# Half of layer 1's keys turned between the layers, and copied by the scalar engine inside layer 1

## The chip, the cores and the metric

The kernel runs on the 8 cores of one Trainium2 chip. Each core takes one of the 8 sequences through the whole model, with its own copy of the weights; the cores do not talk to each other. The metric is the device time of one execution in microseconds, that of the slowest core.

## What is computed

A sequence of 256 tokens of width 128 goes through two gated layers against a context of 256 tokens. Cut to what matters:

```python
x = x + tanh(g_xattn[0]) * causal_attention(layernorm(x), ctx, ctx)          # 16 heads of width 8
x = x + tanh(g_ffn[0])   * fp8_linear(layernorm(x), W8, scale, bias)
x = x + tanh(g_xattn[1]) * attention(layernorm(x) @ wq, ctx @ wk, ctx @ wv, + relative bias) @ wo
x = x + tanh(g_ffn[1])   * mixture_of_experts(layernorm(x), 8 experts, top 2)
```

The second attention is layer 1 here. Its keys `ctx @ wk` do not depend on layer 0, so they can be made at any time before layer 1 reads them. Its bias is applied by multiplying the exponentials of the scores with a table of exponentials of the bias.

## The kernel before, in words

One program per core, with five instruction streams (TensorE PE, VectorE DVE, ScalarE ACT, GpSimd POOL, SyncE SP), each worked off in the order in which it is written and tied to the others by semaphores. The order inside a layer comes from a table of numbers (`order_of_layer0`, `order_of_layer1`): every step has a number, the sorted list is walked by each engine, and an engine does what it owns of each step.

Queries and keys are split into three bf16 parts and stacked in slots, so that a head takes 64 rows. PE turns them in four **pieces** of four heads (`turn_piece`, four 128x128 transposes into one bank of PSUM); ACT or DVE then copies a turned piece to SBUF. Queries of layer 1 go to `qA`, keys to `kS`; a piece of keys takes two copies of 64 rows x 512. Heads 0 to 3 are in piece 0, heads 12 to 15 in piece 3.

Layer 1 for each head h has these steps:

- **first** (`first_pass`, L968): two products of queries and keys into one of three banks (pS0, pS1, pX1), of which DVE takes the negated row maximum (L716). A bank is filled again when DVE has read it.
- **max** and **stack**, once for two heads: PE turns the queries with their maxima (L989), ACT copies them to `qB` (L352).
- **second** (`second_pass`, L999 and L1001): two products of keys with `qB` into pE0 or pE1, of which ACT takes the exponential (L365). The maximum is subtracted in the product.
- **bias**: the product of a head's exponentials with the bias table, by DVE for the heads in `DVE_HEADS` (2, 5, 8, 10, 12, 14, 15; L846) and by POOL for the other nine (L572).
- **values** (L1030), once for four heads, then turns back, reciprocals, `wo`.

In PE's stream first of head 6 stands behind second of head 0, since the table gives them 6 and 5.6.

**Between the layers** PE folds the layer norm's centring into layer 1's weights (L1122 to L1129) in banks pS0, pS1, pE0, pE1, which ACT copies out (`wqc`, `wgc`, `w1c`, `w3c`), then computes the values (L1053). DVE meanwhile ends layer 0: it divides by the sums (L730, L733), adds the residual (L768), takes the statistics and rounds the rows to FP8 (L776 to L797, tile `qz`). PE turns `qz` (L1140), ACT copies it, PE multiplies with the FP8 weights (L1146), DVE adds (L808) and takes statistics, POOL takes the root (L521), and DVE and ACT split layer 1's queries (L814 to L826). Where PE has nothing to do it multiplies a blank tile with itself (`keep_warm`, L1075); the results are read by nobody.

All four pieces of layer 1's keys are turned at the end of layer 0: pieces 0 and 1 into pS0 and pS1, pieces 2 and 3 into pE0 and pE1. ACT copies them there, eight copies in a row, ahead of the weight copies in its stream. PE waits for all eight (`K1s`) before layer 1.

Of the kernel before, what the change touches and what calls it, by code (L numbers as in the profile page):

```python
# [28 lines left out]
HG = 4  # L29
# [29 lines left out]
def order_of_layer0():  # L59

    at = {("table turn",): -9.0, ("table",): -8.5, ("distances",): 0.2, ("write",): 0.25, ("k1",): -4.8, ("k1 out",): -4.7}
    for i in range(PIECES):
        at["K", i] = -8.0 + 0.1 * i
        at["Q", i] = (-5.0, -4.9, 0.5, 3.2)[i]
        at["Q out", i] = (-4.95, 0.5, 2.1, 6.2)[i]
        for k in range(2):
            at["K out", i, k] = (-7.0 + k, -4.9 + 0.05 * k, 0.3 + 0.1 * k, 6.5 + 1.0 * k)[i]
    at["q high", 0], at["q high", 1], at["gates",] = -7.05, -6.4, 2.6
    at["k1 high",], at["v0",], at["k1 rest",], at["k1 middle",], at["k1 low",] = 8.2, 7.0, 12.1, 12.3, 12.6
    for n in range(UNITS0):  # L70
        at["first", n] = n
    for p in range(NP):
        at["max", p] = max(last_unit(p) + 3.05, 1.5 * p + 4.05)
        at["stack", p] = at["max", p] - 0.55
        for h in (2 * p, 2 * p + 1):
            at["second", h] = at["max", p] + min(1.05 + 0.5 * p, 2.05) + 0.75 * (h % 2)
            at["mask", h] = at["second", h] + 0.5
    for g in range(NG):
        for kb in range(NT):
            at["values", g, kb] = at["second", HG * g + HG - 1] + LAG[g] + 0.5 * kb  # L80
        at["out", g] = at["values", g, 1] + 0.6
    for g in range(NG):

        at["turn", g] = at["second", H - 1] + 0.3 + 0.01 * g if g < EARLY else at["values", NG - 1, 1] + 0.3 + 0.01 * g
    at["heads", 0], at["heads", 1] = at["out", NG - 1] - 0.01, at["out", NG - 1] + 0.5
    for i in range(PIECES):
        at["K1", i] = (17.36, 17.37, 19.1, 19.11)[i]
        for k in range(2):
            at["K1 out", i, k] = 18.4 + 0.1 * i + 0.05 * k
    for i in range(DECODE_STEPS):  # L90
        at["decode", i] = UNITS0 + 0.5 * i
    return sorted(at, key=at.get)


def order_of_layer1():

    at = {}
    for i in range(PIECES):
        at["Q", i] = (-1.0, -0.9, -0.8, 1.5)[i]
        at["Q out", i] = (-0.7, -0.6, -0.5, 2.5)[i]  # L100
    for h in range(H):
        at["first", h] = h
    for p in range(NP):
        at["max", p] = 2 * p + 1 + 3.05
        at["stack", p] = at["max", p] + 0.5
        for h in (2 * p, 2 * p + 1):
            at["second", h] = at["max", p] + min(1.55 + 0.5 * p, 2.3) + h % 2
            at["bias", h] = at["second", h] + 0.8
    for g in range(NG):
        for kb in range(NT):  # L110
            at["values", g, kb] = at["second", HG * g + HG - 1] + 4.6 + 0.5 * kb
        at["out", g] = at["values", g, 1] + 0.6
    for g in range(NG):

        at["turn", g] = at["second", H - 1] + 0.3 + 0.01 * g if g < EARLY else at["values", NG - 1, 1] + 0.3 + 0.01 * g
    at["heads", 0], at["heads", 1] = at["out", NG - 1] - 0.01, at["out", NG - 1] + 0.5
    return sorted(at, key=at.get)
# [29 lines left out]
def gated_two_layer_kernel(nc, x, ctx_n, ctx_t, g_x, g_f, w8, w8s, b8, wq, wk, wv, wo, rel, wg, w1, w3,  # L147
# [7 lines left out]
    with ExitStack() as ctx:  # L155
# [147 lines left out]
        def key_piece(layer, i, k):  # L303
            return kS[layer][rows_of(k), 4 * i + k:4 * i + 4:2, :]
# [45 lines left out]
        def _(act):  # L350
            def copy(dst, src, sem):
                nc.scalar.activation(dst, src, ACT.Copy).then_inc(sems[sem], 1)  # L352
# [40 lines left out]
            act.wait_ge(sems["rmax"], TOTAL["rmax"])  # L393
            nc.scalar.activation(tabT[:, :], relT[:, :], ACT.Exp, bias=rmax[:, 0:1]).then_inc(sems["tabT"], 1)

            for item in ORDER0:
                common(0, item)
                if item[0] == "K out" and item[1] != 1:
                    act.wait_ge(sems["K0t"], item[1] + 1)
                    copy(key_piece(0, *item[1:]), keys_turned(keys_bank(item[1])[0], item[2]), "K0a")  # L400
                elif item[0] == "q high":
                    query_copies(0, item[1])
                elif item[0] == "k1 out":
                    act.wait_ge(sems["k1p"], 1)
                    copy(k1f[:, :, :].rearrange("p c d -> p (c d)"), pS[1][:, 0:S], "k1c")
                elif item[0] == "k1 high":
                    copy(slots(kx[1], K_HIGH), repeated(by_head(k1f), 3), "k1hi")
                elif item[0] == "v0":
                    copy(vals[0][:, :, :, 0:DH], ctxn[:, :, :].rearrange("p c (h e) -> p c h e", h=H), "v0c")
                elif item[0] == "gates":  # L410
                    act.wait_ge(sems["ldgates"], TOTAL["ldgates"])
                    nc.scalar.activation(tg[:, :], g_s[:, :], ACT.Tanh).then_inc(sems["tg"], 1)
                elif item[0] == "table":
                    act.wait_ge(sems["tabTt"], TOTAL["tabTt"])
                    copy(tab[:, :], pS[1][0:NBUCKETS, 0:H], "tab")
                elif item[0] == "write":
                    act.wait_ge(sems["distp"], TOTAL["distp"])
                    copy(dist[:, :], pX[1][0:H, :], "dist")
                elif item[0] == "K1 out":
                    i, k = item[1:]  # L420
                    act.wait_ge(sems["K1t"], i + 1)
                    if i == 0:
                        act.wait_ge(sems["blank1"], TOTAL["blank1"])
                    copy(key_piece(1, i, k), keys_turned((pS + pE)[i if i < 2 else i + 1], k), "K1s")

# [26 lines left out]

            for item in ORDER1:
                common(1, item)


            act.wait_ge(sems["atT"], 1)
# [460 lines left out]
        def _(pe):  # L920
# [30 lines left out]
            def first_pass(layer, n):  # L951
# [5 lines left out]
                if layer == 0 and n % 3 == 0:  # L957
                    copied, k = keys_copied(n // 3)
                    pe.wait_ge(sems[copied], k)
                    copied, k = queries_copied(0, n // 3)  # L960
                    pe.wait_ge(sems[copied], k)
                if layer and n % HG == 0:
                    copied, k = queries_copied(1, n // HG)
                    pe.wait_ge(sems[copied], k)
# [116 lines left out]
            for item in ORDER0:  # L1081
# [23 lines left out]
                elif item[0] == "K1":  # L1105
                    i = item[1]
                    if i == 0:
                        pe.wait_ge(sems["k1low"], TOTAL["k1low"])
                    take(("S", i) if i < 2 else ("E", i - 2), "K1s", 2 * (i + 1))
                    turn_piece((pS + pE)[i if i < 2 else i + 1], kx[1], key_row, i, "K1t")  # L1110
                elif item[0] == "distances":
                    take("X1", "dist", 1)
                    pe.wait_ge(sems["ldonehot"], TOTAL["ldonehot"])
# [41 lines left out]
                take(("S", c), "q1parts", c + 4)  # L1155
                mm(pS[c][:, 0:D], x2T[:, c * P:(c + 1) * P], wqc[:, :], start=True, stop=True).then_inc(sems["q1p"], 1)

            keep_warm(pE[1], 16)
            pe.wait_ge(sems["K1s"], TOTAL["K1s"])
            for item in ORDER1:  # L1160
                common(1, item)

# [85 lines left out]
```

## Time and profile before

| | |
|---|---|
| median of 3 runs | 78.7 us (78.64 to 79.27) |
| the profiled execution, its own time | 78.53 us |
| its span, slowest core (3) | 76.8 us (cores 75.8 to 76.8) |
| granted TensorE clock, each core | 1.0 |
| busy share of the span | PE 83%, DVE 83%, ACT 60%, POOL 49% |
| chain that ended last, by engine | PE 39%, DVE 28%, ACT 19% |
| its costliest lines | ACT kS L352 9%, DVE probs L846 9%, DVE qx L716 8% |

The span is from the first to the last instruction of a core; 1.73 us of the profiled execution's time lie around it. Shares of busy time are over the whole span and mix stages with different limits: layer 0 until about 27 us, the stretch between the layers until about 40, layer 1's attention until about 62, the experts after that. An instruction's duration in a row can overlap that of its neighbour on the same engine, so that the distance between two starts is often shorter than the duration. Times of rows are microseconds from the span's start on core 3.

### The profile page before, as it was taken

To read this page: it belongs to the slowest core of one execution; us is meant where nothing else is said; L and a number is where in the kernel's file an instruction comes from. 1 tells how busy PE (TensorE), PEld (TensorE's weight loads), DVE (VectorE), ACT (ScalarE), POOL (GpSimd) and SP (SyncE) were. 2 spreads that over 40 slices of the span, in tenths; PEclk is the share of its full clock that TensorE was granted. 3 is DMA by queue.
4 is the path that set the end of the run, shared out by engine and by line. 5 is a ranking of instruction groups with operands and counts; after the bars stand their busy time and mean duration, and the time that the engine had idled before them with its cause. 6 is when DMAs were issued, how large, how long until landed. Compare 5 with 4: busy or idle time off the path is not lost.

```text
span 76.8 us, 1565 instructions; the slowest of 8 cores (75.8 to 76.8 us)
## 1 busy us (share of the span) xinstructions
PE 63.8 (83%) x518; PEld 36.2 (47%) x518; DVE 64.0 (83%) x179; ACT 46.1 (60%) x104; POOL 37.4 (49%) x66
## 2 busy tenths in 40 slices
PE   2995899996898989999978789596976779999970
PEld 1323673763744457354766265333241358343460
DVE  5577996999999836997596999999999756899980
ACT  3434833859967799986356478668892011395800
POOL 6928880023459580340300039999996000639900
DMA  0650698129999999600000000000000000000002
GB/s 0 175 141 2 149 227 243 48 51 149 109 223 226 248 198 261 199 0 0 0 0 0 9 0 4 0 0 0 0 0 0 0 9 0 0 0 0 0 4 68
DMA packets 6728, 5.27 MB, mean 69 GB/s; under 512 B 1040, under 2 KB 6672, under 8 KB 6720
## 3 DMA queue, kind: packets, MB, share of 16 engines
q1 hardware_dynamic: 6448, 5.04, 29.5%
q10 hardware_dynamic: 272, 0.13, 0.6%
q8 instruction: 4, 0.07, 0.3%
q14 instruction: 4, 0.03, 0.2%
HBM read 5.01 MB, written 0.16 MB: 67 GB/s over the span
## 4 chain that ended last, share of the span: by engine, by line
PE 39%; DVE 28%; ACT 19%; issue 4%; DMA 4%; POOL 2%; ACTq 0%; DVEq 0%; POOLq 0%
ACT kS L352 9%; DVE probs L846 9%; DVE qx L716 8%; PE pO L1030 6%; ACT probs L365 6%; DMA ctxn<-ctx_n 4%; PE pS L1190 4%; PE pE L999 3%; PE pO L1198 3%; PE pX L1190 2%; PE pE L1190 2%; POOL rs L521 2%; DVE xn L626 2%; PE pE L1129 1%; PE pS L968 1%
## 5 line engine op out<-in xcount | busy, mean ns | idle before, releaser
L365 ACT ACTIVATE probs<-pE 128x384 f32<-128x384 f32 (+1 forms) x32 | 16.9, 551 | 5.7 <-PE pE L1001 2.8
L572 POOL TENSOR_TENSOR probs<-probs,ebias 128x512 f32<-128x512 f32 x9 | 13.3, 1505 | 7.2 <-ACT probs L365 7.1
L716 DVE TENSOR_REDUCE qx<-pS 128x2 bf16<-128x512 f32 (+1 forms) x19 | 12.8, 690 | 1.2 <-PE pS L979 0.6
L553 POOL TENSOR_SCALAR_AFFINE_SELECT probs<-probs 128x256 f32<-128x256 f32 x16 | 6.7, 430 | 9.8 <-ACT probs L365 9.4
L999 PE MATMUL pE<-qB,kS 128*128 128x256 bf16 x32 | 8.5, 276 | 1.5 <-ACT probs L365 1.1
L1030 PE MATMUL pO<-probs,vals 128*9 128x256 f32 (+1 forms) x128 | 8.3, 354 | 1.5 <-DVE probs L846 1.2
L846 DVE TENSOR_TENSOR probs<-probs,ebias 128x512 f32<-128x512 f32 x7 | 8.7, 1266 | 0.0
L521 POOL TENSOR_TENSOR rs<-rs,minus_half 128x2 f32<-128x2 f32 x3 | 2.2, 722 | 8.5 <-DVE rs L618 8.5
L716 DVE TENSOR_REDUCE qx<-pX 128x2 bf16<-128x512 f32 x9 | 6.2, 688 | 0.0
L999 PEld LDWEIGHTS pE<-qB,kS 128*128 128x128 bf16 x32 | 3.1, 96 | 5.9 <-ACT probs L365 3.6
L1079 PE MATMUL pS<-blank 128*128 128x512 bf16 x12 | 4.2, 523 | 1.4 <-POOL blank L497 1.4
L989 PE MATMUL pX<-idb,qx 128*128 128x128 bf16 x32 | 4.4, 220 | 0.8 <-ACT qB L352 0.5
L968 PE MATMUL pS<-kS,qA 128*128 128x256 bf16 x22 | 4.1, 275 | 1.2 <-DVE qx L716 1.1
L1030 PEld LDWEIGHTS pO<-probs,vals 128*9 128x9 f32 x128 | 2.4, 89 | 4.7 <-issue 3.8
L1001 PE MATMUL pE<-qB,kS 128*128 128x256 bf16 x16 | 4.4, 272 | 0.0
L521 POOL TENSOR_TENSOR rh<-rh,minus_half 128x2 f32<-128x2 f32 x1 | 0.7, 689 | 7.1 <-DVE rh L621 7.1
L469 ACT ACTIVATE th<-pS,rh 128x512 f32<-128x512 f32 x3 | 2.1, 690 | 3.4 <-POOL rh L521 2.4
L989 PEld LDWEIGHTS pX<-idb,qx 128*128 128x128 bf16 x32 | 2.6, 97 | 2.4 <-ACT qB L352 1.6
L352 ACT ACTIVATE qB<-pX 128x256 bf16<-128x256 bf16 x8 | 3.1, 387 | 0.9 <-PE pX L989 0.9
L352 ACT ACTIVATE kS<-pE 64x512 bf16<-64x512 bf16 x6 | 3.5, 590 | 0.1
L1075 PE MATMUL pE<-blank 128*128 128x256 bf16 x26 | 3.5, 272 | 0.0
L721 DVE COPY o<-pO 128x256 f32<-128x256 f32 x6 | 2.5, 419 | 1.1 <-PE pO L1030 0.9
(224 smaller groups left out, 160.7 us busy)
## 6 DMA issues: line engine op xcount, KB each, us to landing
ebias<-bias_by_distance SPq DMA_DIRECT2D x4, 768.0 KB, 12.9
w_s<-w SPq DMA_DIRECT2D x2, 512.0 KB, 6.7
ctxn<-ctx_n ACTq DMA_DIRECT2D x1, 128.0 KB, 3.4
x_s<-x SPq DMA_DIRECT2D x1, 128.0 KB, 2.8
ctxt<-ctx_t SPq DMA_DIRECT2D x1, 128.0 KB, 3.4
out<-y SPq DMA_DIRECT2D x2, 64.0 KB, 1.6
wk_s<-wk SPq DMA_DIRECT2D x1, 64.0 KB, 3.2
wv_s<-wv SPq DMA_DIRECT2D x1, 64.0 KB, 3.0
```

The lines of the kernel that those rows point to most:

```text
L352: nc.scalar.activation(dst, src, ACT.Copy).then_inc(sems[sem], 1)
L365: nc.scalar.activation(probs[layer][:, g % PB, j, :], pE[h % 2][:, 0:n], ACT.Exp, scale=1.0 if layer else SCALE).then_inc(sems[f"exp{layer ...
L521: pool.tensor_tensor(r[:, :], r[:, :], minus_half[:, :], ALU.pow).then_inc(sems[f"rstd{i}"], 1)
L553: pool.affine_select(out=pu, in_=pu, compare_op=ALU.is_ge, fill=0.0, base=0, pattern=[[0, NT], [1, P]], channel_multiplier=-1).then_inc(se ...
L572: pool.tensor_tensor(pu, pu, bias_of(h), ALU.mult).then_inc(sems["pmp1"], 1)
L716: v.tensor_reduce(dst, pS[n % 3][:, :].rearrange("p (n k) -> p n k", k=width), AX.X, ALU.max, negate=True).then_inc(sems[f"max{layer}"], 1)
L846: v.tensor_tensor(pu, pu, bias_of(h), ALU.mult).then_inc(sems["pmv1"], 1)
L968: last = mm(dst[:, c * S:(c + 1) * S], q[:, c * P:(c + 1) * P], k, start=True, stop=True)
L989: last = tr(dst[:, c * P:(c + 1) * P], qx[layer][:, n:n + 2, :, :].rearrange("p h s e -> p (h s e)"), idb[:, :])
L999: mm(dst[:, 0:S], k[:, 0:P], q, start=True, stop=True)
L1030: last = mm(dst, vals[layer][:, kb, HG * g + j, :], src, start=(kb == 0), stop=(kb == NT - 1), skip_group_check=True)
L1190: mm(bank[:, :], x3T[:, c * P:(c + 1) * P], w[:, cols], start=True, stop=True).then_inc(sems[sem], 1)
```

## The change

Pieces 2 and 3 of layer 1's keys are no longer turned at the end of layer 0. PE turns them behind the query products (L1156) into pO0 and pO1, in place of 8 of the 16 blank products there. Their four copies move from ACT's stream at the end of layer 0 into layer 1's order, two at 0.6 and 0.7, two at 2.6 and 2.7. PE's wait for the keys before layer 1 asks for the first four copies alone; first of heads 8 and 12 wait for the others.

```diff
     at["heads", 0], at["heads", 1] = at["out", NG - 1] - 0.01, at["out", NG - 1] + 0.5
-    for i in range(PIECES):
-        at["K1", i] = (17.36, 17.37, 19.1, 19.11)[i]
+    for i in range(2):
+        at["K1", i] = (17.36, 17.37)[i]
...
 def order_of_layer1():
 
     at = {}
+    for i in (2, 3):
+        for k in range(2):
+            at["K1 out", i, k] = 2.0 * i - 3.4 + 0.1 * k
...
+            def late_keys(i, k):
+                act.wait_ge(sems["K1t"], i + 1)
+                if i == 0:
+                    act.wait_ge(sems["blank1"], TOTAL["blank1"])
+                copy(key_piece(1, i, k), keys_turned((pS + pO)[i if i < 2 else i + 1], k), "K1s")
...
             for item in ORDER1:
                 common(1, item)
+                if item[0] == "K1 out":
+                    late_keys(*item[1:])
...
+                if layer and n in (2 * HG, 3 * HG):
+                    pe.wait_ge(sems["K1s"], 2 * (n // HG + 1))
...
-                    take(("S", i) if i < 2 else ("E", i - 2), "K1s", 2 * (i + 1))
-                    turn_piece((pS + pE)[i if i < 2 else i + 1], kx[1], key_row, i, "K1t")
+                    take(("S", i), "K1s", 2 * (i + 1))
+                    turn_piece(pS[i], kx[1], key_row, i, "K1t")
...
-            keep_warm(pE[1], 16)
-            pe.wait_ge(sems["K1s"], TOTAL["K1s"])
+            for i in (2, 3):
+                take(("O", i - 2), "K1s", 2 * (i + 1))
+                turn_piece(pO[i - 2], kx[1], key_row, i, "K1t")
+            keep_warm(pE[1], 8)
+            pe.wait_ge(sems["K1s"], 4)
             for item in ORDER1:
                 common(1, item)
```

How the table's numbers come out, on the two engines concerned. First ACT at the start of layer 1: `qA1` are the turned queries, `qB1` a stack with its maxima, `probs1` the exponentials, `kS1` the keys. Before:

```order
L352 ACTIVATE qA1<-pE1 128x512 [waits Q1t]
L352 ACTIVATE qA1<-pX0 128x512 [waits Q1t]
L352 ACTIVATE qA1<-pE0 128x512 [waits Q1t]
L352 ACTIVATE qB1<-pX0 128x256 [waits B1t]
L365 ACTIVATE probs1<-pE0 128x512 [waits st1]
L352 ACTIVATE qB1<-pX0 128x256 [waits B1t]
L365 ACTIVATE probs1<-pE1 128x512 [waits st1]
L365 ACTIVATE probs1<-pE0 128x512 [waits st1]
```

And with the change, where lines from L352 on stand 3 further down:

```order
L355 ACTIVATE qA1<-pE1 128x512 [waits Q1t]
L355 ACTIVATE qA1<-pX0 128x512 [waits Q1t]
L355 ACTIVATE kS1<-pO0 64x2x256 [waits K1t] x2
L355 ACTIVATE qA1<-pE0 128x512 [waits Q1t]
L355 ACTIVATE kS1<-pO1 64x2x256 [waits K1t] x2
L355 ACTIVATE qB1<-pX0 128x256 [waits B1t]
L368 ACTIVATE probs1<-pE0 128x512 [waits st1]
L355 ACTIVATE qB1<-pX0 128x256 [waits B1t]
```

All four copies of keys stand ahead of the first stack with its maxima and of the first exponential.

Then PE with the change, from the query products to the first second pass; L977 is first, L998 max, L1008 and L1010 second (L968, L989, L999 and L1001 before):

```order
L1165 MATMUL pS1<-wqc,x2T 128x128 [waits wcc,x2c]
L944 MATMUL pO0<-idb,kx1 128x128 [waits x2]
L944 MATMUL pO0<-idb,kx1 128x128 x3
L944 MATMUL pO1<-idb,kx1 128x128 [waits x2]
L944 MATMUL pO1<-idb,kx1 128x128 x3
L1084 MATMUL pE1<-blank 128x256 x8
L944 MATMUL pE0<-idb,qx1 128x128 [waits q1low,v1c,q1dup,K1s]
```

```order
L998 MATMUL pX0<-idb,qx1 128x128 [waits max1,Q1a]
L998 MATMUL pX0<-idb,qx1 128x128
L977 MATMUL pX1<-kS1,qA1 128x256 [waits max1]
L977 MATMUL pX1<-kS1,qA1 128x256
L1008 MATMUL pE0<-qB1,kS1 128x256 [waits B1a,Q1a]
L1010 MATMUL pE0<-qB1,kS1 128x256
L977 MATMUL pS0<-kS1,qA1 128x256 [waits max1]
L977 MATMUL pS0<-kS1,qA1 128x256
```

The eight turns are new in the first piece. The second piece reads as before: the order of first and second passes on PE is unchanged, first of head 6 (the last two rows) behind second of head 0, which waits for the stack (`B1a`).

## Rows read from the trace of the kernel before

**Rows 1.** The chain that ended last, between the layers: start us, us, what.

```profile
32.19 1.13 PE pE L1129 x2
...
35.28 0.16 PE pX L1140 x2
```

**Rows 2.** DVE between the layers: start us, us, engine line op out<-in xcount [idle before<-releaser].

```profile
28.86 0.43 DVE L721 COPY o<-pO 128x256 f32<-128x256 f32 x1 [0.52 <-PE pO L1030]
29.84 0.28 DVE L730 RECIPROCAL rd<-pX 128x8 f32<-128x8 f32 x2 [0.55 <-PE pX L1042]
...
34.67 0.49 DVE L797 TENSOR_TENSOR qz<-yq,mg 128x128 bf16<-128x128 f32 x2
```

**Rows 3.** PE between the layers, and the weight load of L1140 (PEld).

```profile
28.74 0.62 PE L937 MATMUL pE<-idb,kx 128*128 128x128 bf16 x8
...
35.01 0.29 PEld L1140 LDWEIGHTS pX<-idb,qz 128*128 128x128 bf16 x2
...
37.75 1.91 PE L1075 MATMUL pE<-blank 128*128 128x256 bf16 x16
40.08 0.61 PE L937 MATMUL pE<-idb,qx 128*128 128x128 bf16 x8 [0.42 <-DVE qx L826]
```

**Rows 4.** ACT between the layers.

```profile
29.70 2.44 ACT L352 ACTIVATE kS<-pE 64x512 bf16<-64x512 bf16 x4
...
35.37 0.45 ACT L352 ACTIVATE qzT<-pX 128x128 bf16<-128x128 bf16 x2
```

**Rows 5.** ACT at the start of layer 1.

```profile
41.39 0.60 ACT L352 ACTIVATE qA<-pX 128x512 bf16<-128x512 bf16 x1
42.20 0.60 ACT L352 ACTIVATE qA<-pE 128x512 bf16<-128x512 bf16 x1 [0.22 <-PE pE L937]
43.66 0.39 ACT L352 ACTIVATE qB<-pX 128x256 bf16<-128x256 bf16 x1 [0.85 <-PE pX L989]
44.60 0.60 ACT L365 ACTIVATE probs<-pE 128x512 f32<-128x512 f32 x1 [0.56 <-PE pE L1001]
45.09 0.38 ACT L352 ACTIVATE qB<-pX 128x256 bf16<-128x256 bf16 x1
...
46.26 0.60 ACT L365 ACTIVATE probs<-pE 128x512 f32<-128x512 f32 x1 [0.30 <-PE pE L1001]
```

**Rows 6.** PE at second of head 0 and first of head 6.

```profile
44.18 0.27 PE L999 MATMUL pE<-qB,kS 128*128 128x256 bf16 x1
...
44.40 0.38 PE L968 MATMUL pS<-kS,qA 128*128 128x256 bf16 x2
```

**Rows 7.** The chain that ended last, in layer 1.

```profile
41.76 5.16 DVE qx L716 x9
...
47.15 1.22 DVE probs L846
...
54.31 5.62 DVE probs L846 x4
```

**Rows 8.** POOL in layer 1, whole and from its third product on.

```profile
45.34 13.43 POOL L572 TENSOR_TENSOR probs<-probs,ebias 128x512 f32<-128x512 f32 x9 [7.07 <-ACT probs L365]
...
47.79 2.94 POOL L572 TENSOR_TENSOR probs<-probs,ebias 128x512 f32<-128x512 f32 x2
```

**Rows 9.** One line's instructions: duration ns min/median/max, first and last start us.

```profile
L846 DVE TENSOR_TENSOR probs<-probs,ebias x7: 678/1224/1757, 47.2 to 59.2; 128x512 f32<-128x512 f32 x7
...
L572 POOL TENSOR_TENSOR probs<-probs,ebias x9: 1263/1544/1805, 45.3 to 57.0; 128x512 f32<-128x512 f32 x9
```

**Rows 10.** The first blank products, as rows 9, and the mean clock of core 3.

```profile
L1079 PE MATMUL pS<-blank x12: 379/603/634, 1.4 to 5.2; 128*128 128x512 bf16 x12
...
core 3: 76.8 us, clock 1.000
```

**Rows 11.** PE turning heads back right behind a DVE copy, later in the program.

```profile
61.17 0.42 DVE L721 COPY o<-pO 128x256 f32<-128x256 f32 x1 [0.42 <-PE pO L1030]
...
61.65 0.44 PE L1042 MATMUL pX<-idf,o 128*128 128x128 f32 x2 [0.17 <-DVE o L721]
```

More of the change, by code:

```diff
@@ L419, in _ @@
                 elif item[0] == "K1 out":
[L420 to L424, printed above, removed]
+                    late_keys(*item[1:])
             act.wait_ge(sems["wc"], 2)
@@ L456, in _ @@
                 common(1, item)
+                if item[0] == "K1 out":
+                    late_keys(*item[1:])
             act.wait_ge(sems["atT"], 1)
```

## The prediction, made before the change was run

> **What bounds the kernel now.** I read the page's chain of waits first. It puts ACT's copies of keys at the top of its lines, and between the layers it runs from them into PE: the third weight product starts at 32.19, just behind the last key copy, and PE reaches the turn of `qz` at 35.28 [rows 1]. The last of those copies ends at 29.70 + 2.44 = 32.14 [rows 4]. Read alone, that says that every key copy taken away shortens the program.
>
> The timeline of DVE over the same stretch says otherwise. From the reciprocals at 29.84 DVE works through layer 0's end, and the second half of `qz` is ready at 34.67 + 0.49 = 35.16 [rows 2]. PE loads the first half of `qz` at 35.01 and the second about 0.2 later [rows 3], so the weight loads already follow DVE's two results. Two chains end within 0.1 us of each other, and the change touches only one.
>
> In layer 1 DVE is the engine that never rests: nine maxima in 5.16 us from 41.76, a bias product at 47.15, and at the end four of them in 5.62 us from 54.31 [rows 7]. POOL's nine bias products run from 45.34 for 13.43 us, to 58.77, with no idle time after the first [rows 8]. The durations of both kinds spread widely, DVE's from 678 to 1757 ns and POOL's from 1263 to 1805 [rows 9], though all have one shape: they hold each other up. DVE's product of 47.15 takes 1.22 and ends at 48.37, 0.58 behind POOL's next start at 47.79 [rows 7, 8]. So DVE waited until POOL's product was over, and needed about 0.6 itself. POOL's product of 47.79 in turn is longer than an undisturbed one. From 45.34 to 54.31 + 5.62 = 59.93 the two behave like one resource that is never free: nine products of POOL at 1.23 (the distance of undisturbed starts, estimated from 47.79 - 45.34 for two) and seven of DVE at 0.6 make 15.3 us, against 14.6 that pass. Whatever delays the first exponential, and with it POOL's first product, delays the end of layer 1.
>
> **What the change takes away between the layers.** On ACT, four copies at 0.61 (2.44 for four [rows 4]). On PE, the eight turns of 28.74, at most 0.62 us [rows 3], and its wait for the bank pE1, which ends at 32.19 [rows 1]. By my estimate PE would be ready for `qz` up to 1.0 earlier, but `qz` comes from DVE. Does DVE start earlier? Its reciprocals wait for PE's last turns back of layer 0, which wait for DVE's own copy, 28.86 to 29.29 [rows 2]. Later in the program the same pair of turns starts 0.06 behind such a copy and takes 0.44 [rows 11]. That gives 29.29 + 0.06 + 0.44 = 29.79 and DVE at 29.83, against 29.84 now. The eight key turns in front were hidden behind the copy. ACT could take the first `qzT` when its turn is done, 35.35 instead of 35.37 [rows 4]. I take 0.05 us for the whole, between 0 and 0.15 (the distance by which PE's stream reached `qz` behind DVE).
>
> **What it adds there.** Eight turns in place of eight blank products. Sixteen blank products take 1.91 and eight turns at most 0.62 [rows 3]. PE is done 0.3 to 0.5 earlier, near 39.2 instead of 37.75 + 1.91 = 39.66, and waits for the queries at 40.08 as before. Cost nothing, as long as PE's clock stays; its cover is the wait for DVE's split of the queries.
>
> **What it adds in layer 1.** ACT's stream is now: turned queries 1 and 2, two key copies, queries 3, two key copies, first stack. The copy of 41.39 is over by 42.00 [rows 5]. Behind it stand five copies of 0.61 where one stood with idle time around it: 42.00 + 5 x 0.61 = 45.05 for the start of the first stack, against 43.66. **The first stack is 1.39 us late.** The 0.22 + 0.85 of ACT's idle time there hide 1.07 of the 2.44; the other 0.02 is rounding. ACT's idle time ahead of its first query copy can't be used, since the keys stand behind it in the stream.
>
> Who waits? PE's second of head 0 starts 0.52 behind the start of the stack copy (44.18 [rows 6]), now 45.57, and the first exponential 0.94 behind it, now 45.99 instead of 44.60 [rows 5]. In PE's queue behind that second pass stands first of head 6. It starts 0.22 later (44.40 [rows 6]), 45.79, and its products last 0.38, so DVE can take maximum 6 at 46.20. DVE is ready for it at 41.76 + 6 x 0.60 = 45.36 [rows 7]. DVE stalls for 0.84.
>
> Next the bias product of head 2, for which DVE would be ready at 46.20 + 3 x 0.60 = 48.00. The stack of heads 2 and 3 is copied behind the first exponential, 0.49 after its start (45.09 against 44.60 [rows 5]): 46.48 to 46.86. From there PE needs 0.13 to wake (43.66 + 0.39 to 44.18 [rows 5, 6]), 0.11 for the turn of the next pair and 0.42 for the second pass until ACT can start. The third exponential starts at 47.52 (46.26 now [rows 5]) and ends at 48.12. DVE's product could start at 48.15, 1.00 later than its 47.15.
>
> By DVE and PE alone the kernel would lose 1.00. POOL loses more: its first product follows the first exponential and moves from 45.34 to 46.73, its next ones start at 47.96 and 49.19. DVE's product of 48.15 then meets POOL's of 47.96 and waits until 49.19, ends at about 49.79, and maximum 9 starts 1.4 later than now. From there DVE and POOL take turns as before, with everything 1.4 behind. ACT and PE, late by 1.26 at the third exponential, have idle time enough to stay with DVE. So **layer 1 loses 1.39**, as the shared work starts 1.39 late and was without a gap.
>
> The Trainium skill (SBUF — State Buffer, Who interferes with whom) states that DVE instructions with two SBUF inputs and GpSimd instructions that read SBUF exclude each other for a whole instruction, whoever starts first. The trace agrees, with 0.58 us from POOL's end to DVE's end in a product of 1.22. By that rule the sum is the 1.39 that the rows give; if they merely slowed each other, it would be the 1.00 of DVE's own wait.
>
> The waits of first of heads 8 and 12 for the late keys cost nothing: the last key copy ends at 45.05, and first of head 8 starts after 46.5.
>
> **The sum.** 78.53 for the profiled execution, less 0.05, plus 1.39, is 79.87. That execution is 0.17 under the median of 78.7, so the same sum on the median is 80.04. I say 79.9. The ends of layer 1's term are 0.84, if only DVE's first stall survives, and 1.39 + 0.35: when DVE asks for its product of head 5, POOL starts a new one at the same moment by my walk (52.12 and 52.10), and if POOL comes first, one more product of 1.1 lies ahead, of which some 0.75 come back at the end where POOL runs out sooner.
>
> **The rivals.**
> *Only DVE's own wait counts* (22%). POOL ends at 58.77 now, about 1.1 before DVE, so it has slack at the end, and if DVE slips in ahead of POOL when they meet, DVE keeps only its own 0.84 to 1.00. Against it: each product that POOL has left over at the end costs DVE a wait. 78.53 - 0.05 + 0.84 to 1.00 = 79.3 to 79.5.
> *Not slower* (8%): ACT's copies vanish in its idle time. It has 1.63 us of idle time ahead of the first exponential (0.22, 0.85, 0.56 [rows 5]), and DVE needs first of head 6 only by 45.36, which allows a stack start of up to 45.36 - 0.38 - 0.22 - 0.52 = 44.24, that is 0.58 of delay. If back-to-back copies overlapped as exponentials do (0.49 apart, not 0.61) and queries 3 were not behind them, the delay would come near this point, and the time would be 78.5. If PE's earlier readiness of 1.0 counted as well, as the chain of waits suggests, 77.5. The rows of four copies in 2.44 speak against the first, DVE's 35.16 against the second.
> *PE's clock falls* (8%). Blank products are halved, and from about 39.2 until the first pass at about 41.35 PE does nothing but wait and turn. The clock stands at 1.00 on average over the core, the 2.4 GHz level [rows 10], and now that stretch starts only at 39.66. At the slow pace of the first blank products a 512-column product takes up to 634 ns against 379 [rows 10], 0.06 more for 128 columns. Twelve turns and the first pass ahead of maximum 0 would cost 0.75 + 0.25 = 1.0, on top of the forecast: 80.9.
> The Trainium skill (TensorE: Matmul & The Clock Gate, Part 4: PE-mode transpose) says that turns do not count as activity that raises the clock, which speaks against this change. No row here shows turns alone holding or losing the clock.
> The change not doing what it says is no case: the order of instructions shows it on both engines.
>
> **How the numbers follow.** The forecast has 62% (79.9, with 79.6 to 80.3 as its own range, the upper end for the product of head 5). The range takes it and the DVE rival and reaches toward the clock: 79.2 to 80.6; some 2 in 10 are left out. One per cent, 0.79 us, is about what a measurement of this kernel can tell from no change; slower by over that begins at 79.49. The forecast and the clock rival lie above it, the DVE rival half: 0.59 + 0.08 + 0.11 = 0.78. Within 1%: the DVE rival's other half, 0.04 of the case in which it is not slower and 0.03 of the forecast, 0.18. Faster: 0.04, the other half of the case in which it is not slower, at 77.5.
>
> **What the profile after would show.** Between the layers the reciprocals of L730 still near 29.8 and the start of the queries' turns near 40.05, though ACT's weight copies stand some 1.5 to 2 us earlier. In layer 1 four key copies of 0.6 between ACT's query copies, the first stack near 45.0, the first exponential near 45.95, DVE idle for some 0.8 ahead of maximum 6, POOL's first product near 46.7, the last bias product ending near 61.3. The forecast is wrong if the queries' turns start 0.4 or more earlier, if ACT's copies overlap, if DVE shows no idle time before maximum 6, or if DVE's last bias product ends less than 1.2 later than now.

## The result

| | before | after |
|---|---|---|
| median | 78.8 us (78.64 to 79.27, 4 runs) | 80.06 us (79.79 to 80.32, 4 runs) |
| ratio after to before | | 1.0167 (1.0132 to 1.0202) |
| profiled execution, its time | 78.53 us | 80.1 us |
| its span, slowest core (3) | 76.8 us | 78.4 us |

The kernel is slower by 1.26 us. Medians are of all executions; ratios, here and below, compare the fast ones alone, those in which neither die runs longer at a lower clock and the time is within 1.5% of the kernel's fastest. Two things are in the 1.26, and the list of cores tells them apart (span and mean granted clock of each):

```profile
core 0: 77.5 us, clock 1.000
core 1: 77.3 us, clock 1.000
core 2: 77.9 us, clock 0.978
core 3: 78.4 us, clock 0.978
```

The slowest core is one of two whose clock fell. On the page a row is new that shows where (the span in 40 slices of 1.96 us, tenths of full speed, slices 24 and 25 are 45 to 49 us):

```profile
PEclk9999999999999999999999955999999999999999
```

**Between the layers.** DVE and PE of core 3, as [rows 2, 3] before:

```profile
28.93 0.42 DVE L728 COPY o<-pO 128x256 f32<-128x256 f32 x1 [0.52 <-PE pO L1039]
29.89 0.28 DVE L737 RECIPROCAL rd<-pX 128x8 f32<-128x8 f32 x2 [0.53 <-PE pX L1051]
...
34.71 0.48 DVE L804 TENSOR_TENSOR qz<-yq,mg 128x128 bf16<-128x128 f32 x2
```

```profile
35.05 0.43 PE L1149 MATMUL pX<-idb,qz 128*128 128x128 bf16 x2 [0.22 <-DVE qz L804]
...
38.14 1.04 PE L1084 MATMUL pE<-blank 128*128 128x256 bf16 x8
40.02 0.61 PE L944 MATMUL pE<-idb,qx 128*128 128x128 bf16 x8 [0.84 <-DVE qx L833]
```

PE is ready for `qz` early and waits 0.22 us for DVE, where it had come just in time before. From DVE's copy of the last sums to the queries' turns 28.93 to 40.02 = 11.09 pass, against 28.86 to 40.08 = 11.22 [rows 2, 3]. The other cores give the same (11.09 to 11.10 against 11.20 to 11.22). So 0.13 us is the whole gain from 2.44 us less work on ACT and eight turns and a bank wait less on PE.

**In layer 1**, on core 0, whose clock stayed. ACT, as [rows 5]; the first query turns start at 39.60 there:

```profile
40.90 0.60 ACT L355 ACTIVATE qA<-pX 128x512 bf16<-128x512 bf16 x1
41.40 1.20 ACT L355 ACTIVATE kS<-pO 64x512 bf16<-64x512 bf16 x2
42.61 0.60 ACT L355 ACTIVATE qA<-pE 128x512 bf16<-128x512 bf16 x1
43.11 1.19 ACT L355 ACTIVATE kS<-pO 64x512 bf16<-64x512 bf16 x2
44.33 0.38 ACT L355 ACTIVATE qB<-pX 128x256 bf16<-128x256 bf16 x1
45.27 0.60 ACT L368 ACTIVATE probs<-pE 128x512 f32<-128x512 f32 x1 [0.56 <-PE pE L1010]
```

The four key copies stand between the query copies and the first stack. Who waits for that stack, on PE, DVE and POOL of core 0:

```profile
44.85 0.27 PE L1008 MATMUL pE<-qB,kS 128*128 128x256 bf16 x1 [1.24 <-ACT qB L355]
```

```profile
45.49 1.29 DVE L723 TENSOR_REDUCE qx<-pS 128x2 bf16<-128x512 f32 x2 [0.53 <-PE pS L977]
...
47.44 1.61 DVE L853 TENSOR_TENSOR probs<-probs,ebias 128x512 f32<-128x512 f32 x1
...
53.76 6.82 DVE L853 TENSOR_TENSOR probs<-probs,ebias 128x512 f32<-128x512 f32 x5
```

```profile
46.01 13.42 POOL L579 TENSOR_TENSOR probs<-probs,ebias 128x512 f32<-128x512 f32 x9 [8.22 <-ACT probs L368]
```

PE now waits 1.24 us, DVE 0.53 ahead of maximum 6. POOL takes as long as before from its first product to its last (13.42 against 13.43 [rows 8]).

The cores reach layer 1 up to 1 us apart, so I compare them from the start of the first query turns (the row L944, L937 before; it is 40.08 on core 3 before and 39.60 on core 0 after). Each time below is a row's start, or its end for the last column, less that start, in us:

| | first stack | first exponential | POOL's first product | last bias product ends |
|---|---|---|---|---|
| before, all 8 cores | 3.58 | 4.52 | 5.26 | 19.84 |
| after, six cores at clock 1.0 | 4.73 | 5.67 | 6.41 | 20.98 |
| after, cores 2 and 3 | 4.73 | 5.88 | 6.61 | 21.47 |

Cores at one clock agree within 0.02. The change costs 1.15 us at the stack, at the exponential, at POOL's start and 1.14 at the end of layer 1's products, and 0.5 more where the clock falls. Busy times and granted clock of core 3, as the windows of the trace give them (the columns are us, then busy us and count of PE, PEld, DVE, ACT, POOL, then the clock):

```profile
44.00:46.00 2.00, 0.76 (x5) 0.56 (x5) 1.38 (x3) 1.20 (x4) 0.00 (x0) 0.83 0.00 0
46.00:48.00 2.00, 2.00 (x14) 1.47 (x13) 1.31 (x3) 1.47 (x3) 1.37 (x2) 0.50 0.04 8
48.00:50.00 2.00, 1.91 (x15) 1.34 (x14) 1.53 (x4) 1.44 (x4) 1.23 (x2) 0.81 0.01 4
```

The clock is at 0.50, the 1.2 GHz level, from about 45.3 to 48.7. It fell right behind PE's wait of 1.24 us, which core 3 has as core 0 has it:

```profile
45.28 0.36 PE L1008 MATMUL pE<-qB,kS 128*128 128x256 bf16 x1 [1.24 <-ACT qB L355]
```

PE's second passes then start 0.21 apart instead of 0.11, and DVE waits 0.93 instead of 0.53 ahead of maximum 6, and once more ahead of maximum 7:

```profile
46.32 0.70 DVE L723 TENSOR_REDUCE qx<-pS 128x2 bf16<-128x512 f32 x1 [0.93 <-PE pS L977]
47.38 0.70 DVE L723 TENSOR_REDUCE qx<-pS 128x2 bf16<-128x512 f32 x1 [0.37 <-PE pS L977]
```

In the four timed executions 2, 2, 3 and 5 of the 8 cores stand at 0.978 on average, and in each the slowest core, which sets the time, is one of them. A mean of 0.978 is one fall of 3.4 us to half in 78 us; where in the program it lies, only a trace shows.

### The profile page after: what moved, and what is told of

Its sections match the earlier page's. It is cut to its first block, busy times and chain, and to the rows that moved or that the text cites. A ratio compares the mean times of both kernels' runs of the same rounds, so it can differ in the third digit from the quotient of the medians.

```text
span 78.4 us, 1549 instructions; the slowest of 8 cores (77.0 to 78.4 us)
## 1 busy us (share of the span) xinstructions
PE 64.3 (82%) x510; PEld 36.7 (47%) x510; DVE 63.9 (82%) x179; ACT 46.3 (59%) x104; POOL 37.0 (47%) x66
## 4 chain that ended last, share of the span: by engine, by line
DVE 40%; PE 26%; ACT 16%; issue 7%; DMA 4%; POOL 4%; DVEq 0%; POOLq 0%
DVE probs L853 10%; ACT kS L355 5%; DVE qx L723 5%; PE pO L1039 5%; ACT probs L368 5%; DMA ctxn<-ctx_n 4%; PE pE L1008 3%; PE pO L1210 3%; DVE bn L619 2%; POOL rs L528 2%; DVE xn L633 2%; DVE ev L890 2%; DVE sil L884 2%; ACT qA L355 2%; PE pX L1123 1%
## 5 line engine op out<-in xcount | busy, mean ns | idle before, releaser
L579 POOL TENSOR_TENSOR probs<-probs,ebias 128x512 f32<-128x512 f32 x9 | 12.8, 1453 | 9.3 <-ACT probs L368 9.2
L1008 PE MATMUL pE<-qB,kS 128*128 128x256 bf16 x32 | 8.9, 289 | 2.7 <-ACT qB L355 1.5
L1008 PEld LDWEIGHTS pE<-qB,kS 128*128 128x128 bf16 x32 | 3.2, 101 | 7.1 <-ACT probs L368 3.6
L998 PE MATMUL pX<-idb,qx 128*128 128x128 bf16 x32 | 4.7, 232 | 0.8 <-ACT qB L355 0.5
L977 PE MATMUL pS<-kS,qA 128*128 128x256 bf16 x22 | 4.8, 313 | 0.5 <-DVE qx L723 0.4
L1010 PE MATMUL pE<-qB,kS 128*128 128x256 bf16 x16 | 4.8, 300 | 0.0
L355 ACT ACTIVATE kS<-pO 64x512 bf16<-64x512 bf16 x8 | 4.7, 584 | 0.1
L998 PEld LDWEIGHTS pX<-idb,qx 128*128 128x128 bf16 x32 | 2.7, 104 | 2.8 <-ACT qB L355 1.8
L1012 PE MATMUL pE<-qB,kS 128*128 128x128 bf16 x16 | 3.3, 219 | 0.0
```

Source lines behind the costliest of these rows:

```text
L579: pool.tensor_tensor(pu, pu, bias_of(h), ALU.mult).then_inc(sems["pmp1"], 1)
L977: last = mm(dst[:, c * S:(c + 1) * S], q[:, c * P:(c + 1) * P], k, start=True, stop=True)
L998: last = tr(dst[:, c * P:(c + 1) * P], qx[layer][:, n:n + 2, :, :].rearrange("p h s e -> p (h s e)"), idb[:, :])
L1008: mm(dst[:, 0:S], k[:, 0:P], q, start=True, stop=True)
L1010: last = mm(dst[:, S:2 * S], k[:, P:S], q, start=True, stop=True)
```

## The experiments

The theory after the result: the place of the four copies delays the first exponential by 1.15; the bias products on POOL and DVE share one resource without a gap, so the end moves by as much; PE's new wait lets the clock fall on some cores, which adds up to 0.5. Times in brackets are those of the table above, of cores at clock 1.0.

### Is it the place of the copies?

`e6_spread`, the copies at other places:

```diff
-            at["K1 out", i, k] = 2.0 * i - 3.4 + 0.1 * k
+            at["K1 out", i, k] = (-0.65, -0.64, 2.6, 6.65)[2 * i - 4 + k]
```

> The changed kernel with the four late copies at other places of ACT's order: the two of piece 2 ahead of the first query copy, where ACT waits for PE anyway, one of piece 3 behind query copy 3, one behind the second exponential. The same work on every engine, other places only. Theory (the place of the copies is the loss): the first stack is no more than 0.05 late, the first exponential too, and the time is that of the kernel before, within 0.2. Rival (2.44 us more work on ACT inside layer 1 costs wherever it stands): 0.5 to 1.2 above the kernel before. If the halved blank products let the clock fall by themselves, some cores show less than 1.0 here too, and the time is 0.3 to 0.5 above.

78.64 us against 78.92, ratio 0.9965 (0.9941 to 0.9989). ACT on core 1:

```profile
39.20 1.19 ACT L355 ACTIVATE kS<-pO 64x512 bf16<-64x512 bf16 x2
40.54 0.60 ACT L355 ACTIVATE qA<-pE 128x512 bf16<-128x512 bf16 x1 [0.15 <-PE pE L944]
...
42.51 0.58 ACT L355 ACTIVATE kS<-pO 64x512 bf16<-64x512 bf16 x1
43.47 0.38 ACT L355 ACTIVATE qB<-pX 128x256 bf16<-128x256 bf16 x1 [0.38 <-PE pX L998]
```

Two copies fill the time in which ACT waits for the query turns, one fits ahead of the stack with 0.38 to spare. The fourth stands behind the second exponential. It makes the third one 0.3 late, and with it DVE's product of head 2 starts 7.22 behind the query turns instead of 7.07:

```profile
47.12 1.07 DVE L853 TENSOR_TENSOR probs<-probs,ebias 128x512 f32<-128x512 f32 x1
```

Yet stack and end are where they were (3.57, 19.84). The same work in layer 1 costs nothing at these places, and the small gain, 0.28 by the medians, agrees in sign with the 0.13 between the layers. One of the ten executions had one core at 0.978 (80.1 us); of the 19 executions of the kernel before beside it two had.

`e4_no_copies` takes ACT's late copies away altogether; heads 8 to 15 of layer 1 then attend with zero keys:

```diff
-                if item[0] == "K1 out":
-                    late_keys(*item[1:])
...
+                    pool.memset(key_piece(1, i, k), 0.0).then_inc(sems["K1s"], 1)
```

> The changed kernel without the four late key copies on ACT; POOL writes zeros to these keys in its idle time instead, so heads 8 to 15 of layer 1 attend with zero keys. The turns on PE stay. Theory (the copies are the whole loss in layer 1, and DVE hides what is taken from ACT and PE between the layers): the first stack stands again 3.6 us behind the start of the queries' turns, and the time is that of the kernel before less 0.05, within 0.2. Rival (the chain of waits is right that ACT and PE set the pace between the layers): 0.4 to 1.0 below the kernel before.

78.93 against 78.92, ratio 1.0034 (1.0009 to 1.0058). The stack stands at 3.75 and the end at 20.04, 0.2 late where I expected 0.0. The cause is the experiment's own: POOL's four fills run from 38.29 for 2.31 us, and DVE's two casts of the queries (core 3), 0.29 each without them, take longer.

```profile
39.17 0.37 DVE L835 CAST qx<-rq 128x256 bf16<-128x256 f32 x1
...
40.28 0.47 DVE L835 CAST qx<-rq 128x256 bf16<-128x256 f32 x1
```

That is 0.08 + 0.18 = 0.26. Less this, the time is 0.25 below the kernel before by the medians and the same as before by the ratio, and the trace has it 0.1 below (0.20 more at the end, 0.03 less between the layers): no gain of 0.4 to 1.0 between the layers, even with nothing left to pay.

### DVE's wait, or the shared work?

`e3_first67` takes away DVE's wait ahead of maximum 6:

```diff
-        at["first", h] = h
+        at["first", h] = h if h not in (6, 7) else 5.4 + 0.01 * h
```

> The changed kernel with first of heads 6 and 7 moved ahead of second of head 0 in the order (5.46 and 5.47 instead of 6 and 7), which takes away DVE's wait before maximum 6 but leaves the first exponential and POOL's first product as late as in the changed kernel. Theory (POOL and DVE share one resource in the bias products, and its late start is the whole loss): DVE's wait before maximum 6 is gone, but the last bias product ends as late as in the changed kernel, about 21.0 us behind the start of the queries' turns on an undisturbed core (20.98 there, 19.85 in the kernel before), give or take 0.2. Rival (DVE's own wait of about 0.5 is what is lost): the end comes 0.5 earlier, 20.4 to 20.5.

79.97 us, ratio 1.0153 (1.013 to 1.0177). DVE's maxima follow each other without a wait on all cores, and the end stays at 20.98 to 21.00, as the theory has it. But DVE has another wait in its place. Core 0, where the query turns start at 39.17:

```profile
44.45 1.28 DVE L723 TENSOR_REDUCE qx<-pS 128x2 bf16<-128x512 f32 x2
...
47.02 1.61 DVE L853 TENSOR_TENSOR probs<-probs,ebias 128x512 f32<-128x512 f32 x1 [0.68 <-ACT probs L368]
...
53.34 6.83 DVE L853 TENSOR_TENSOR probs<-probs,ebias 128x512 f32<-128x512 f32 x5
```

What DVE saves at the maxima it waits for the exponential of head 2, and that head's product starts 7.84 behind the query turns, exactly as in the changed kernel (47.44 - 39.60), against 7.07 before. So this run shows only that the late first of head 6 is not the loss. It doesn't tell POOL's late start (1.15) from DVE's own late product (0.77), since the late exponentials delay both. In `e6_spread` DVE's product was 0.15 late and POOL's start was not, and the end stayed; the next run moves POOL alone.

`e5_pool_late` does the opposite, on the kernel before: POOL alone starts late.

```diff
                     pool.wait_ge(sems["exp1"], h + 1)
+                    if h == 0:
+                        pool.memset(idle[:, :], 0.0).then_inc(sems["idled"], 1)
```

> The kernel before, with one more instruction on POOL: behind its wait for the first exponential it first fills an unused tile with zeros, some 1.0 us, so that only POOL's first bias product is late. ACT, PE and DVE are untouched and DVE never has to wait for a maximum. Theory (bias products of POOL and DVE share one resource that is never free): the last bias product ends later by as much as POOL's first one starts later, within 0.15. Rival (POOL has 1.15 us of slack, since its last product ends 1.15 ahead of DVE's): the end moves by 0.3 or less.

80.1 us, ratio 1.0174 (1.0133 to 1.0215). Core 4, query turns at 40.27:

```profile
45.50 1.01 POOL L574 MEMSET idle<- 128x1100 f32 x1 [7.05 <-ACT probs L367]
46.48 13.34 POOL L576 TENSOR_TENSOR probs<-probs,ebias 128x512 f32<-128x512 f32 x9
```

POOL's first product is 0.95 late, and the last one of DVE ends 0.84 to 0.96 late (20.68 to 20.80), though the first exponentials, the maxima up to head 8 and the start of DVE's first product (7.07) stand where they stood. The 1.15 us between POOL's end and DVE's end are no slack. The time moved more than that, by 1.3. One core was at 0.978 in three of four executions; in the profiled one the fall lay at 62.6 to 66.0 us on core 5 and cost it 1.0 behind the products. Core 0 reached layer 1 late (40.82), which I can't explain.

`e11_head13` moves one product from POOL to DVE, on the kernel before:

```diff
-DVE_HEADS = (2, 5, 8, 10, 12, 14, 15)
+DVE_HEADS = (2, 5, 8, 10, 12, 13, 14, 15)
```

> The kernel before with the bias product of head 13 moved from POOL to DVE (8 on DVE, 8 on POOL). Theory (one shared resource, on which a product of POOL holds about 1.1 and one of DVE about 0.6): POOL's last product is gone and DVE's waits shrink by 1.1 while DVE gets 0.6 more, so the last bias product ends about 0.5 earlier, 19.3 us behind the start of the queries' turns, and the time is 0.4 to 0.5 below the kernel before. Rival (DVE is the bound, it is busy without a gap): 0.6 above it.

78.28 us, ratio 0.9942 (0.9922 to 0.9963), the end at 19.36. DVE has more work and ends 0.48 earlier. Core 0:

```profile
53.17 6.35 DVE L846 TENSOR_TENSOR probs<-probs,ebias 128x512 f32<-128x512 f32 x6
```

Six products in 6.35 us, against four in 5.62 [rows 7]: 1.06 each instead of 1.4, as DVE meets POOL less often.

`e9_early` starts the shared work earlier and changes nothing else:

```diff
+    at["max", 0], at["stack", 0], at["second", 0], at["second", 1] = 3.9, 4.4, 4.95, 5.5
```

> The kernel before with the first stack's turn one place earlier in layer 1's order (3.9, ahead of first of head 4) and second of heads 0 and 1 at 4.95 and 5.5, so that the first exponential can start 0.2 to 0.3 earlier; no work is added or taken away. Theory (the first exponential starts the work that POOL and DVE share, and that work has no gap): the last bias product ends earlier by as much as POOL's first product starts earlier, 0.2 to 0.3, and the time is 0.2 to 0.3 below the kernel before. Rival (the end is set by the maxima and what follows them, which do not move): the same time within 0.1, or above it if exponentials 2 and 3 come later.

78.47 us, ratio 0.9958 (0.993 to 0.9987). POOL starts 0.14 earlier (5.12), less than the 0.2 to 0.3 I had put, and the end comes 0.14 earlier (19.70), though DVE's first product starts where it did, 7.07 behind the query turns. The other half of the 0.28 by which the median is lower these rows don't show. POOL and DVE on core 3, query turns at 39.97:

```profile
45.09 2.50 POOL L573 TENSOR_TENSOR probs<-probs,ebias 128x512 f32<-128x512 f32 x2 [6.92 <-ACT probs L366]
...
47.04 1.09 DVE L847 TENSOR_TENSOR probs<-probs,ebias 128x512 f32<-128x512 f32 x1
```

So the end follows POOL's start both ways with DVE's first product in its place (`e5_pool_late`, `e9_early`), it stays when that product is late and POOL's start is not (`e6_spread`), and it comes earlier when DVE takes work from POOL (`e11_head13`). That the shared work sets the end of layer 1 is shown.

### What lets the clock fall?

`e1_blanks16`:

```diff
-            keep_warm(pE[1], 8)
+            keep_warm(pE[1], 16)
```

> The changed kernel with all 16 blank products kept behind the eight turns, so that PE works until about 39.9 instead of 39.2; nothing else differs. Theory (the key copies set the loss, and the halved blank products let the clock fall on some cores): the clock is 1.0 on all cores, the first stack stays about 1.15 late, and the time is 1.0 to 1.2 above the kernel before, so about 0.3 below the changed kernel. Rival (the fall comes from PE's new wait of 1.24 us for the first stack, not from the blank products): some cores still show 0.978, and the time stays 1.2 to 1.4 above the kernel before.

79.94 us, ratio 1.0133 (1.0092 to 1.0173), with 3, 2, 1 and 2 cores at 0.978. I had expected none; by the clock the rival holds, though the time, 1.02 above the kernel before, is what the theory had put. The profiled execution is the one with three, at 80.86 us: on cores 0 and 7 the clock falls at 45.3, behind the wait, on core 2 at 63.1 to 66.5, far from it, as on one core of `e5_pool_late`. PE of core 7 works through to the query turns, and the clock falls all the same:

```profile
38.08 1.91 PE L1084 MATMUL pE<-blank 128*128 128x256 bf16 x16
39.97 0.61 PE L944 MATMUL pE<-idb,qx 128*128 128x128 bf16 x8
...
45.23 0.37 PE L1008 MATMUL pE<-qB,kS 128*128 128x256 bf16 x1 [1.24 <-ACT qB L355]
```

```profile
46.00:48.00 2.00, 2.00 (x14) 1.50 (x12) 1.35 (x3) 1.43 (x3) 1.41 (x2) 0.50 0.00 0
```

`e2_fill` fills PE's wait for the stack:

```diff
+                if layer and h == 0:
+                    pe.wait_ge(sems["Q1a"], 1)
+                    keep_warm(pE[1], 10)
                 dst = pE[h % 2]
```

> The changed kernel with ten more blank products, put on PE directly ahead of second of head 0, where PE waits 1.24 us for the first stack; they take about 1.07. Theory (that wait, on top of the waits ahead of it, lets the clock fall on some cores): all cores keep 0.996 or more, the bias products end 21.0 us behind the start of the queries' turns on every core, and the time is 0.8 to 1.1 above the kernel before, some 0.2 to 0.4 below the changed kernel. Rival (the clock falls for another reason, and the blank products change nothing): some cores show 0.978 again and their bias products end at 21.3 to 21.5.

79.75 us, ratio 1.0142 (1.0094 to 1.019), no core below 0.996 in any of four executions, and the end at 20.98 to 21.01 on all eight. Core 0:

```profile
43.80 1.25 PE L1087 MATMUL pE<-blank 128*128 128x256 bf16 x10
45.20 0.27 PE L1011 MATMUL pE<-qB,kS 128*128 128x256 bf16 x1
```

The 0.97 above the kernel before is what the copies cost without the clock, 1.14 - 0.13 = 1.01 by the trace. `e3_first67`, where two first passes stand in the same wait, kept its clock in four executions as well. So all eight executions with the wait of 1.24 us have cores at 0.978, and none of the eight in which something fills it. That the wait brings the fall at 45 us is shown by this. The ratios of after, `e1_blanks16` and `e2_fill` overlap; it is the clock's rows that carry this, not the times. Cores stand at 0.978 without it too, now and then, also in the kernel before, and why one core falls and another does not is open.

`e7_before8`, the kernel before with half of the blank products:

```diff
-            keep_warm(pE[1], 16)
+            keep_warm(pE[1], 8)
```

> The kernel before with 8 blank products instead of 16 behind the query products, and nothing else changed; PE then waits 0.9 more for DVE's split of the queries. Theory (blank products there are not needed while no second wait follows): the clock stays at 0.996 or more on all cores and the time is that of the kernel before within 0.2. Rival (halving them lets the clock fall by itself): some cores show 0.978, and the time is 0.2 to 0.5 above.

79.54 us, ratio 1.0106 (1.0041 to 1.017), single cores at 0.978 in two of four. That looked like the rival, but the fall in the trace lay at 7.7 to 11.1 us, ahead of the change; that core started its query turns at 41.52, the others by 40.12. The same program again, as `e7b_before8`:

> The same program as the run e7_before8 (the kernel before with 8 blank products instead of 16), once more and in more rounds, since that one showed 0.978 on single cores in two of four executions, and in the one with a trace the fall lay at 7 to 11 us, ahead of the place that was changed. If the fall hangs on the fewer blank products: single cores at 0.978 again and 0.3 to 0.8 above the kernel before. If it was there by chance: no core below 0.996 in most executions and the time of the kernel before within 0.2.

78.76 against 78.75, ratio 0.9997 (0.9965 to 1.0028). By the time it was chance; my expectation of the clock was wrong. 8 of the 12 executions have cores below 0.996, and 11 of the 23 of the kernel before that ran between them. But none of the twelve has a core at 0.978: the low values, 0.992 and less, are other ones, in nearly every case of two neighbouring cores together, and both programs have them. What causes them is open. So half of the blank products cost no time here. Why `e7_before8` came out 0.8 us slower in its four executions is open too; the twelve don't repeat it.

### A version that beats both

`e10_heads`: copies as in `e6_spread`, 16 blank products, heads 11 and 13 on DVE. `e12_all`: the order of `e9_early` on top.

```diff
-DVE_HEADS = (2, 5, 8, 10, 12, 14, 15)
+DVE_HEADS = (2, 5, 8, 10, 11, 12, 13, 14, 15)
```

> The late key copies spread as in the run e6_spread, 16 blank products behind the eight turns, and the bias products of heads 11 and 13 both on DVE (9 on DVE, 7 on POOL). Theory: as with head 13 alone (0.48 for one head), each product moved frees 1.1 and adds 0.6, so the last bias product ends 0.8 to 1.0 earlier than in the kernel before, 18.9 to 19.0 behind the start of the queries' turns, and the time is 0.8 to 1.1 below the kernel before. Rival (with POOL done early DVE alone is the bound, or the exponentials are): little more than the 0.5 of head 13 alone.

> The run e10_heads with the earlier first stack of the run e9_early on top. Theory: if the shared work still sets the end, another 0.2 earlier; with POOL's last products gone from the end, DVE's own work may set it, and then nothing more comes of the earlier start. Time 0.8 to 1.3 below the kernel before.

`e10_heads` takes 77.53 us, ratio 0.9822 (0.9755 to 0.9889), end at 18.88. `e12_all` takes 77.41 us, ratio 0.9825 (0.9766 to 0.9884), end at 18.74. DVE of `e10_heads`, core 1:

```profile
53.02 5.88 DVE L853 TENSOR_TENSOR probs<-probs,ebias 128x512 f32<-128x512 f32 x7
```

Two heads give 0.96, as two times 0.48, and the earlier stack its 0.14. By the medians the versions are 1.22 and 1.34 us faster than the kernel before (78.75), a little more than the 0.8 to 1.1 and 0.8 to 1.3 I had put; 0.96 + 0.13 = 1.09 of the 1.22 stands in the rows. Their times don't tell the two apart.

## Why the prediction came out as it did

The time is 80.06 where 79.9 was forecast. The forecast mechanism holds, two of its terms made it 0.33 too high together, and a term for the clock, up to 0.5, was missing; that they nearly cancel is luck. Point by point:

- **The gap between the layers hides the relief**: right. Taken as 0.05 with bounds 0 to 0.15, measured 0.13. Up to DVE's `qz` the gain is 0.03 (28.93 to 34.71 against 28.86 to 34.67 [rows 2]). The rest comes behind it: ACT's first `qzT` copy, at 35.32 in the trace after, starts 0.61 behind `qz` instead of 0.70 [rows 2, 4]. I had given that step 0.02.
- **The first stack 1.39 late**: the mechanism right, the term mis-sized; it is 1.15. I had five copies at 0.61. A copy of keys starts 0.50 behind a copy of queries (41.40 against 40.90), and only what stands behind a copy of keys starts 0.60 to 0.61 later. From the second query copy to the stack 3.43 pass (40.90 to 44.33) instead of 3.66 (41.39 to 45.05). That copies overlap was among the signs that I had named against the forecast.
- **DVE waits 0.84 ahead of maximum 6**: the trace has 0.53 of idle time. The overlap of copies is 0.24 of the 0.31. The rest is how I counted: the 0.84 is from where maximum 6 would start, 0.60 behind maximum 5, and the idle time is from where maximum 5 ends, 0.69 behind its start. Counted as I did, maximum 6 is 0.61 late (5.89 behind the query turns instead of 5.28), and 0.84 - 0.24 = 0.60.
- **The end moves by the delay of the first exponential, not by DVE's own wait**: right, 1.14 for 1.15; `e5_pool_late`, `e9_early` and `e6_spread` show it, `e3_first67` doesn't, as DVE's own path stays late there. I had named an end less than 1.2 later as a sign against the forecast; it was 1.14, since the delay itself was smaller than the 1.39. The rival in which only DVE's wait counts would now give 0.61 at maximum 6 or 0.77 at its first product. The rule of the Trainium skill (SBUF — State Buffer, Who interferes with whom), that such instructions exclude each other, fits it: in `e11_head13` an instruction added to DVE and taken from POOL shortens the stretch. POOL's products were counted too long in the 15.3 us of shared work: that run gives back 0.48 + 0.60 = 1.08 for one, not 1.23.
- **The product of head 5 could go either way, for 0.35**: it does. In the one profiled execution of `e7b_before8` the end is at 19.83 on core 3 and at 20.17 on core 2, where DVE came second and its product took 1.82. Two of eight cores had it there, and core 2 of `e1_blanks16` has it in the changed order of copies (21.33 with its clock still at full speed). Core 2 of `e7b_before8`:

```profile
50.65 1.82 DVE L846 TENSOR_TENSOR probs<-probs,ebias 128x512 f32<-128x512 f32 x1
```

- **The clock stays**: this step failed. I had given its fall 8%, for the halved blank products and the turns, and put it ahead of the first pass at 1.0 us. It fell on 2 to 5 of 8 cores in every execution, in the profiled one later than that, behind PE's wait for the stack, and cost the two cores there 0.5. I had worked out that PE would stand still there (second of head 0 at 45.57 against 44.18) and did not ask what that does to its clock. The Trainium skill's rule on turns (TensorE: Matmul & The Clock Gate, Part 4: PE-mode transpose) was not what decided: with 16 blank products behind the turns the clock fell as well (`e1_blanks16`), and with 8 and no wait of 1.24 us behind them (`e6_spread`) it stayed in nine of ten executions.

The misses are of opposite sign. For the profiled execution the sum was 79.87 and the time is 80.1: 0.25 in layer 1 and 0.08 in the gap made the sum too high, 0.49 for the clock and 0.07 in layer 0 too low, 0.23 net. In the median the clock is worth less than on one core, since without the falls another core would be slowest: taking 0.5 off the cores at 0.978, I estimate from the spans of all cores 0.5, 0.4, 0.2 and 0.2 for the four executions, and `e2_fill`, which keeps its clock, is 0.97 above the kernel before where this one is 1.26. The sum by the rows of core 3 is 0.07 more in layer 0, 0.13 less between the layers and 21.47 - 19.84 = 1.63 more in layer 1: 1.57, against 1.6 of the spans.

## What to carry over

Where two engines hold each other up, both look busy or nearly so and neither's end shows the slack: count the shared work as one resource, and see what starts it. A run that takes away one wait tests nothing if the next wait takes its place: read the engine's rows behind it. An engine that is idle between two stages gives nothing to a copy that stands behind its next wait in the stream; ask for each moved instruction in which wait it will stand, and look for that wait's start. A new wait of PE has a second price in its clock, and on eight cores the unluckiest one sets the time.

## What was not expected of the hardware

- PE's clock fell to 0.50 for about 3.4 us (45.3 to 48.7 on core 3) behind a wait of only 1.24 us, on some cores and not on others that ran the same program with the same waits; ten blank products in that wait kept it in all of four executions. Falls of the same length lay on single cores of other runs at 7.7 us, behind a wait of PE of 1.86 us (`e7_before8`), and at 63.1 us, 1.7 us behind the end of one of 1.55 us (`e1_blanks16`, where core 1 waits 1.24 there and does not fall).
- A copy of keys on ACT overlaps the query copy ahead of it (0.50 apart for 0.60 long), but nothing overlaps a copy of keys ahead of it: the next one, of either form, starts 0.60 to 0.61 behind (for 0.58 to 0.59 long).
- While POOL's fills ran, DVE's casts took 0.37 and 0.47 instead of 0.29 in `e4_no_copies`, though neither reads two tensors.
